# Own banks for the last three steps of layer 1, filler products in the last step of layer 0, logit products in two halves

**Trace summary.** How to read it: one execution, slowest core, us unless ns; L and a number is a source line. 1 busy time by engine, 2 the same in 40 slices (tenths; PEclk the granted TensorE clock), 3 DMA queues, 4 the chain that set the end, 5 groups by cost and what they waited for, 6 DMA issues and landing times. The chain is left out here.

```text
span 4091.0 us, 80596 instructions
## 1 busy us (share of the span) xinstructions
PE 3043.2 (74%) x19219; PEld 2547.7 (62%) x19220; DVE 2103.6 (51%) x8183; ACT 1600.5 (39%) x3438; POOL 3004.6 (73%) x3200
## 2 busy tenths in 40 slices
PE   7888888888888888888836666666666666666666
PEld 6666666666666666666636656666656565666665
DVE  6777777777777777777743222222222222222222
ACT  5565555556565555555612211212121212111111
POOL 3777777777777777777737777777777777777776
PEclk9999999999999999999968887888888878888888
DMA  7555555555545454555544444444444444444443
GB/s 232 141 132 138 133 133 133 133 134 135 137 131 135 130 135 130 136 134 136 132 82 124 117 116 117 117 122 116 116 117 117 121 118 116 117 117 117 116 116 89
DMA packets 446504, 518.20 MB, mean 127 GB/s; under 512 B 198374, under 2 KB 346537, under 8 KB 446473
## 3 DMA queue, kind: packets, MB, share of 16 engines
q0 software_dynamic: 100032, 208.27, 21.9%
q1 hardware_dynamic: 265958, 268.01, 21.6%
q10 hardware_dynamic: 80482, 41.57, 3.6%
HBM read 470.23 MB, written 47.29 MB: 127 GB/s over the span
## 5 line engine op out<-in xcount | busy, mean ns | idle before, releaser
L1557 POOL DMA_INDIRECT rows<-x_table,src_idx x1563 | 1492.4, 955 | 530.9 <-issue 530.9
L761 POOL DMA_INDIRECT rows<-xl_table,src_idx x1563 | 1494.8, 956 | 478.4 <-issue 456.4
L845 PE MATMUL pA<-wmsg,edge_of 128*128 128x136 f32 x3126 | 407.0, 283 | 124.3 <-DVE edge_of L1238 122.7
L1579 PE MATMUL pA<-edge_of,dst_row 128*128 128x128 f32 x1568 | 303.5, 373 | 232.4 <-DMA rows<-x_table,src_idx 218.9
L980 ACT ACTIVATE relu_h<-ph 128x512 f32<-128x512 f32 x391 | 231.3, 597 | 618.8 <-PE ph L803 618.8
L845 PEld LDWEIGHTS pA<-wmsg,edge_of 128*128 128x128 f32 x3126 | 380.5, 190 | 135.1 <-issue 132.0
L1651 ACT ACTIVATE relu_h<-ph,b 128x128 f32<-128x128 f32 x196 | 72.0, 368 | 987.7 <-PE ph L1615 918.3
L1579 PEld LDWEIGHTS pA<-edge_of,dst_row 128*128 128x128 f32 x1568 | 282.5, 279 | 248.0 <-issue 247.4
L1579 PE MATMUL pT<-node_of,dst_row 128*128 128x128 f32 x1558 | 293.5, 366 | 188.8 <-DMA rows<-x_table,src_idx 184.3
L803 PE MATMUL ph<-node_of,xr_win 128*128 128x512 f32 (+1 forms) x782 | 411.7, 652 | 9.3 <-issue 6.5
L1035 ACT ACTIVATE node_of<-dst_row,first_node 128x1024 f32<-128x1024 int32 x196 | 405.6, 2069 | 1.5 <-DVE first_node L1149 1.5
(11 more groups left out here) (197 smaller groups left out, 5463.2 us busy)
## 6 DMA issues: line engine op xcount, KB each, us to landing
dst_row<-in_dst SPq DMA_DIRECT2D x195, 513.0 KB
dst_row<-in_edge_attr SPq DMA_DIRECT2D x195, 512.0 KB
rows<-xl_table,src_idx POOLq DMA_INDIRECT x1563
rows<-x_table,src_idx POOLq DMA_INDIRECT x1563
sums_table<-win ACTq DMA_DIRECT2D x196, 68.0 KB
xr_win<-xr_table SPq DMA_DIRECT2D x196, 64.0 KB
relu_h<-x_table SPq DMA_DIRECT2D x196, 64.0 KB
out_x<-relu_h ACTq DMA_DIRECT2D x196, 64.0 KB
```

Of the source, the lines that this page charges most:

```text
L761: pool.indirect_dma_start(rows[s][:, t, 0:DW], None, xl_table[:, :], bass.IndirectOffsetOnAxis(ap=src_idx[s][:, t:t + 1], axis=0))\
L845: ins = pe.matmul(pA[k][:, 0:WC], edge_of[k][:, t, :], w[:, t, :], start=(t == 0), stop=(t == tiles(g) - 1))
L1557: pool.indirect_dma_start(rows[s][:, t, 0:D], None, x1_table[:, :], bass.IndirectOffsetOnAxis(ap=src_idx[s][:, t:t + 1], axis=0))\
L1579: ins = pe.matmul(bank, m[:, t, :], one_hot[:, t, :], start=(k == 0 and t == 0), stop=(k == 1 and t == n - 1))
```

**Timings so far.**

| | before |
|---|---|
| time, median of 3 runs | 4083.47 us (4081.91 to 4086.42) |
| the profiled execution: own time | 4092.8 us |
| the profiled execution: span | 4091.0 us |
| mean granted TensorE clock | 0.891 |
| busy: PE, DVE, ACT, POOL | 3043.2, 2103.6, 1600.5, 3004.6 us |
| layer 0, first and last gather start | 76.8 and 2047.0 us |
| layer 1, first and last gather start | 2102.8 and 4070.4 us |

**Computes.**

```python
def _L0_gnn_ref(x, edge_index, W_l, W_r, att, bias, ln_gamma, ln_beta):      # 200000 edges, 12500 nodes
    ...
    xl = (x @ W_l).reshape(N, HEADS, C)
    xr = (x @ W_r).reshape(N, HEADS, C)
    h = xl[src] + xr[dst]
    e = jnp.einsum('ehc,hc->eh', jax.nn.leaky_relu(h, NEG_SLOPE), att)
    emax = jax.ops.segment_max(e, dst, num_segments=N)
    ...
    p = jnp.exp(e - emax[dst])
    denom = jax.ops.segment_sum(p, dst, num_segments=N)
    alpha = p / denom[dst]
    msg = alpha[:, :, None] * xl[src]
    out = jax.ops.segment_sum(msg, dst, num_segments=N).reshape(N, HID) + bias
    out = out + x
    ...                                                                       # layer norm of out
def _L1_gnn_ref(node_feat, edge_feat, src, dst, W1, b1, W2, b2):
    ...
    m = node_feat[src] + edge_feat
    neigh = jax.ops.segment_sum(m, dst, num_segments=node_feat.shape[0])
    h = 2.0 * node_feat + neigh
    h = h @ W1 + b1
    h = jnp.where(h > 0, h, 0.01 * h)
    return h @ W2 + b2
x = _layernorm(x + _L0_gnn_ref(x, edge_index, L0_gnn_W_l, ...), axis=-1)
x = _layernorm(x + _L1_gnn_ref(x, edge_attr_128, src, dst, L1_gnn_W1, ...), axis=-1)
```

**Modification.** It does the following.

- Layer 0: the logit products of a group are issued as tiles 0 to 3 ahead of the message sums and tiles 4 to 7 behind them; the row of node numbers for the edge one-hots moves from the bank of the logits to another bank, with two waits of VectorE on the merges that use that bank.
- In the last step of layer 0, TensorE does four and five products of the identity with itself, whose results are not used.
- ScalarE loads its registers for the last merges, and for the left-over windows of layer 1, earlier.
- Layer 1: one more round of the loop is written out. In the last steps the attribute products of the sums come ahead of the wait for the gathered rows, the last two windows have output banks of their own, the last three have output buffers of their own and are stored by SP, and VectorE takes statistics in another order.

```diff
-def walk(eng, tag, groups, step, back, extra=0, wants=()):
-    loops = (groups - back) // U
+def walk(eng, tag, groups, step, back, extra=0, wants=(), unrolled=0):
+    loops = (groups - back) // U - unrolled
     pool = []
...
         weights = by_head(pT1[:, 2 * P:2 * P + H * T])
-        near_row = pT2[:, T * NA:T * NA + P]
+        near_row = ph[1][:, 3 * T // 4, :]
         pick = pA[1][0:1, 256:256 + WC]
...
-                def attend(g):
-                    if g.at_least(1):
+                def attend(g, half):
+                    out_t = logit_all[:, 0:tiles(g) * NA].rearrange("p (h t) -> p t h", t=tiles(g))
+                    if half == 0 and g.at_least(1):
                         pe.wait_ge(S("logits_made"), g.times(1, 0))
-                    out_t = logit_all[:, 0:tiles(g) * NA].rearrange("p (h t) -> p t h", t=tiles(g))
-                    for t in range(tiles(g)):
-                        if t % 4 == 0:
-                            pe.wait_ge(S("relu_ready"), g.times(2, 1 + t // 4))
+                    if 4 * half < tiles(g):
+                        pe.wait_ge(S("relu_ready"), g.times(2, 1 + half))
+                    for t in range(4 * half, min(4 * half + 4, tiles(g))):
                         ins = pe.matmul(out_t[:, t, :], relu_h[0][:, t, :], att_heads[:, :], start=(t == 0), stop=(t == tiles(g) - 1))
-                    ins.then_inc(S("products_ready"), 1)
+                        if t == tiles(g) - 1:
+                            ins.then_inc(S("products_ready"), 1)
...
+                def keep_going(n):
+                    for _ in range(n):
+                        pe.matmul(ph[0][:, 0, :], ident[:, :], ident[:, :], start=True, stop=True)
                 def step(g, near):
...
                         pe.transpose(pT1[0:H, P:2 * P], run_h[:, :, 0], ident[:, :]).then_inc(S("ends_across"), 1)
+                    if more and not beyond:
+                        keep_going(4)
                     if beyond:
...
                           .then_inc(S("carry_back"), 1)
+                    if more and not beyond:
+                        keep_going(5)
                     if merge_phase(g) == 2:
                         merge_combine(merge_of(g), 0)
+                    if beyond:
+                        attend(g + 1, 0)
                     if g.at_least(1):
...
                     if beyond:
-                        attend(g + 1)
+                        attend(g + 1, 1)
                         act.load([home], homes[0:1, 0:1])
+                        act.load(last_homes, homes[0:1, spots - LAST:spots])
                     if later:
...
+                last_homes = act_last[:] = [act.alloc_register(f"act_home{k}") for k in range(LAST)]
                 sweep(act, groups, step, spans)
-                last_homes = act_last[:] = [act.alloc_register(f"act_home{k}") for k in range(LAST)]
-                act.load(last_homes, homes[0:1, spots - LAST:spots])
                 act.reg_add(n_out, n_out, 16)
...
                         first_of(g + 2)
+                    if merge_phase(g) == 1:
+                        v.wait_ge(S("m_b_normed"), merge_of(g).times(1, 1))
+                    if not more:
+                        v.wait_ge(S("m_residual"), merge_of(g).times(1, 2))
                     if g.at_least(1):
...
+        last = groups - 1
         def in_range(g, n):
             return g.j is not None or 0 <= g.c < n
+        def tail_place(k):
+            return -1 if k.j is not None else k.c - (windows - TAIL)
+        def out_bank_of(k):
+            return banks[tail_place(k) - 1] if tail_place(k) >= 1 else out_bank
+        def out_slot_of(k):
+            return out_slot[2 + tail_place(k)] if tail_place(k) >= 0 else out_slot[k.c % 2]
...
                 walk(sp, "sp1", groups, step, BACK, EXTRA, [(starts, 1, 2, windows)])
+                tail_starts = [sp.alloc_register(f"sp_tail{k}") for k in range(TAIL)]
+                sp.load(tail_starts, starts[0:1, windows - TAIL:windows])
+                for k in range(windows - TAIL, windows):
+                    wait_alone(sp, sp_waits, S("normed"), k + 2)
+                    wait_alone(sp, sp_waits, S("rows_out"), 16 * k + 32)
+                    sp.dma_start(out_rows(sp, tail_starts[k - windows + TAIL]), out_slot_of(Group(None, k)))\
+                      .then_inc(S("rows_out"), 16)
...
-                def visit(bank, s, one_hot, n):
-                    for k, m in enumerate((attr[s], rows[s][:, :, 0:D])):
+                def visit(bank, s, one_hot, n, parts=(0, 1)):
+                    for k in parts:
+                        m = rows[s][:, :, 0:D] if k else attr[s]
                         for t in range(n):
...
-                def sum_group(g, span):
+                def attr_landed(g):
+                    wait_alone(pe, pe_waits, S(f"attr_in{g.c % U}"), g.use(16, 16 if tiles(g) == T else 16 * len(shares_of_last)))
+                def sum_further(g, span):
                     s = g.c % U
...
-                    wait_alone(pe, pe_waits, S(f"attr_in{s}"), g.use(16, 16 if tiles(g) == T else 16 * len(shares_of_last)))
                     wait_alone(pe, pe_waits, S(f"gathered1{s}"), g.use(16 * T, 16 * tiles(g)))
                     further_windows(pe, n, span, further)
+                def bank_and_marks(g):
                     pe.wait_ge(S("added"), g.times(1, 1))
                     pe.wait_ge(S("edge_made"), g.times(1, 1))
+                def sum_group(g, span):
+                    s = g.c % U
+                    attr_landed(g)
+                    sum_further(g, span)
+                    bank_and_marks(g)
                     visit(banks[s], s, edge_buf[s], tiles(g)).then_inc(S("neigh_summed"), 1)
...
+                def sum_attr(g):
+                    s = g.c % U
+                    attr_landed(g)
+                    bank_and_marks(g)
+                    visit(banks[s], s, edge_buf[s], tiles(g), (0,))
+                def sum_rows(g, span):
+                    s = g.c % U
+                    sum_further(g, span)
+                    visit(banks[s], s, edge_buf[s], tiles(g), (1,)).then_inc(S("neigh_summed"), 1)
                     pe.wait_ge(S("act_made"), k.times(1, 2))
-                    pe.wait_ge(S("normed"), k.times(1, 1))
-                    product_down(h_slot[k.c % 2], x1_slot[k.c % U]).then_inc(S("x1_used"), 1)
+                    if tail_place(k) >= 1:
+                        pe.wait_ge(S("added"), U + k.c - 1)
+                    else:
+                        pe.wait_ge(S("normed"), k.times(1, 1))
+                    product_down(h_slot[k.c % 2], x1_slot[k.c % U], out_bank_of(k)).then_inc(S("x1_used"), 1)
                 def step(g, near):
-                    for stage, lag in ((across, 0), (up, 1), (down, 2)):
-                        if in_range(g + -lag, windows):
-                            stage(g + -lag)
-                    if in_range(g, groups):
-                        sum_group(g, near(0, g))
-                walk(pe, "pe1", groups, step, BACK, EXTRA, [(spans, 2, 0, groups)])
+                    if g.j is None and g.c == last - 1:
+                        sum_attr(g)
+                        across(g)
+                        up(g + -1)
+                        down(g + -2)
+                        sum_rows(g, near(0, g))
+                        down(g + -1)
+                    elif g.j is None and g.c == last:
+                        across(g)
+                        sum_attr(g)
+                        up(g + -1)
+                        sum_rows(g, near(0, g))
+                    else:
+                        for stage, lag in ((across, 0), (up, 1), (down, 2)):
+                            if in_range(g + -lag, windows):
+                                stage(g + -lag)
+                        if in_range(g, groups):
+                            sum_group(g, near(0, g))
+                walk(pe, "pe1", groups, step, BACK, EXTRA, [(spans, 2, 0, groups)], 1)
...
+                def take_root(k):
+                    act.wait_ge(S("f_var"), k.times(1, 1))
+                    root(stat[k.c % 2][:, 0, :], "f_std")
                 def finish(k, start):
                     st = stat[k.c % 2][:, 0, :]
-                    act.wait_ge(S("f_var"), k.times(1, 1))
-                    root(st, "f_std")
-                    act.wait_ge(S("rows_out"), k.times(16, 16))
+                    if tail_place(k) < 0:
+                        act.wait_ge(S("rows_out"), k.times(16, 16))
                     act.wait_ge(S("f_offset"), k.times(1, 1))
-                    scale(out_slot[k.c % 2], st, "normed")
-                    wait_alone(act, act_waits, S("normed"), k.times(1, 2))
-                    wait_alone(act, act_waits, S("rows_out"), k.times(16, 32))
-                    act.dma_start(out_rows(start), out_slot[k.c % 2]).then_inc(S("rows_out"), 16)
+                    scale(out_slot_of(k), out_bank_of(k), st, "normed")
+                    if tail_place(k) < 0:
```

(73 more changed lines are left out.)

**Predicted.** GpSimd's row gathers were taken to bound both layers, so only the drains could shorten: 1.2 us in layer 0, 5.5 in layer 1 and 0.5 for an early load, 7.2 us, from 4083.5 to 4076.3 us, range 4071.5 to 4081.5.

**Outcome.** About level: a run takes 0.1% less time than it did.

| | before | after |
|---|---|---|
| time, median of 40 runs each | 4082.72 us (4080.37 to 4086.42) | 4078.62 us (4076.28 to 4081.78) |
| ratio, 95% interval | | 0.999 [0.9985, 0.9995] |
| the profiled execution: own time, span | 4092.8, 4091.0 us | 4077.9, 4076.1 us |
| mean granted TensorE clock | 0.891 | 0.884 |
| busy: PE, DVE, ACT, POOL | 3043.2, 2103.6, 1600.5, 3004.6 us | 3083.4, 2098.8, 1600.2, 2993.9 us |

What follows compares the result with a forecast made beforehand.

Steps and rivals of the forecast that it cites:

- GpSimd's gather chain sets both layers: Both layers: 1563 row gathers each, 0.955 us busy and about 0.3 us of issue apiece, bound the time and stay untouched.
- The feared stall of the code written out behind layer 1's loop: Layer 1: peeled code stalls on its first pass, helping make 4086 us; chance of over 0.2% slower 0.04.
- Attribute products ahead of the rows: End of layer 1: group 194's attribute sums run before its rows land, so the following add comes about 2.9 us sooner.
- Statistics taken behind the last add: End of layer 1: window 193's statistics after the next add bring the last add from 4080.56 to about 4076.3 us.
- A bank for each of the last windows: End of layer 1: the last down product no longer waits 2.25 us for a scale; roughly 6.4 us of chain remains.
- The whole of layer 1: Layer 1's drain: last store issued near 4082.7 instead of 4088.17 us, 5.5 us sooner; the early load may add 0.5.
- the early load of a span: Layer 1: loading the left-over span early may add 0.5 us of gain.
- Filler products and a register load moved forward: End of layer 0: fillers keep the clock up, giving up to 1.5 us; the load off ScalarE's end gives perhaps 0.7.
- Two halves of the logit products: Layer 0's steady step: splitting them around the sums moves work inside a step GpSimd sets, 0 us.
- the new wait at the end: End of layer 0: VectorE's new wait on the residual product takes back about 1 us.
- layer 0's part, put at 1.2 us: End of layer 0: net gain of about 1.2 us from filler products and moved register load, less VectorE's new wait.

**Why the prediction was right in its sign and 3 us too large.**

The forecast was 7.2 us less, from 4083.5 to 4076.3 us. Measured were 4.1 us less (2.0 to 6.1), 4078.6 us, which lies within the stated range of 4071.5 to 4081.5. The main cause of the measured gain is layer 1's drain, the stretch from its last gather to the end. With layer 1's part alone the kernel took 4077.14 us against 4082.41, 5.3 us less. The drain took 20.6, 20.3, 18.7 and 18.7 us in the four traces with the old code of layer 1, and 14.0, 14.7, 14.8 and 15.9 us in the four with the new code unaltered, 4.7 us less on average. The single pair of before and after, 20.6 and 14.0, overstates it.

**GpSimd's gather chain sets both layers.** This was right. From first to last gather, layer 0 took 1966.4 us with the change, 1966.0 with layer 1's part alone and 1966.3 with all but the halves. In the steady step TensorE's wait for the one-hots fell from 122.7 us to 1.6 and the one for the gathers rose from 125.4 us to 171.6, and the gathers came no sooner. The feared stall of the code written out behind layer 1's loop doesn't show either: its gathers took 1962.2 us with that code and 1962.2 without, each in one trace of the same chip.

**Attribute products ahead of the rows: 2.9 us forecast.** Putting them back behind the rows cost 3.05 us of time. The traces give less. The sums of group 194 ended 6.0, 5.0, 3.3 and 3.3 us after the last gather's start with the old code and 1.6, 2.2, 2.4 and 3.2 us with the new, 2.0 us sooner on average. The size depends on the clock. With the old code TensorE had waited 3.85 and 2.21 us ahead of the first half of these sums, which then took 3.75 and 3.64 us (granted clock 0.50 and 0.52, the level of 1.2 GHz). In the other two traces it had waited 1.44 and 1.28 us, and the same products took 2.02 us at 2.4 GHz (granted clock 1.00 in the first of them). The Trainium skill, TensorE: Matmul & The Clock Gate, HAM oscillation — how this bites in real kernels, describes this shape: products that follow a wait for a transfer start at the low clock, at every tile. Here two traces of four agree, and in the other two group 194 started at the full clock. The forecast read its 2.9 us from a trace of the slow kind.

**Statistics taken behind the last add: 1.4 us forecast** (the 4.3 us by which the last add was to come sooner, less the 2.9). This term was too large. From the end of group 194's sums to the last add it took 4.2 to 4.3 us in the four traces with the old code and 3.6 to 3.8 in the four with the new, 0.6 us less. No run changed the order of the statistics alone.

**A bank for each of the last windows: 7.6 us from last add to last store were to become 6.4.** They became 6.3 in all four traces with the new code. The other three traces of the old code have 8.3, so the chain gained 1.8 us on average. Sharing one bank again made it 8.0 us in the trace and 2.0 us in time. The whole of layer 1 was put at 5.5 us and 0.5 us for the early load of a span, 6.0 together; measured alone it was 5.3 us, and 4.7 in the traces. No run shows the 0.5 us by itself.

**Filler products and a register load moved forward: 1.5 and 0.7 us.** Both alone gave 2.2 us of time (4087.58 against 4089.81 us). The traces give 1.4 us for the filler products and about 0.5 us for the load, as the table below shows. It cuts the time between the layers at the first product of the last merge inside the steps and at the instruction that opens the last group's one-hots (`dst_rel`); us in each trace:

| layer 0 has | last gather to merge | merge to `dst_rel` | `dst_rel` to layer 1's first gather |
|---|---|---|---|
| none of the three | 12.2, 12.1 | 14.8, 14.8 | 28.8, 28.8 |
| filler products and load | 13.3, 13.6 | 13.4, 13.4 | 28.3, 28.4 |
| halves | 12.5 | 17.8 | 28.9 |
| halves and load | 13.3 | 17.8 | 28.7 |
| all three, merge at the full clock | 12.2, 12.2 | 14.3, 14.3 | 28.3, 28.3 |
| all three, merge at the low clock | 12.3, 11.8 | 15.3, 15.1 | 28.2, 28.2 |

The first column differs by 1.8 us, but not by kernel: it is long where both the products of group 194's rows and those of its target rows ran at the low clock.

**Two halves of the logit products: 0 us in a steady step, and 1 us for the new wait at the end.** The 0 us was right. At the end, where the filler products run and the merge is at the full clock, the price is the 1.0 us that was forecast (14.3 against 13.4 us). It is this wait:

```profile
2055.50 0.70 PE L600 MATMUL ph<-sums,ident 128*128 128x256 f32 x2
...
2056.47 1.03 PE L600 MATMUL ph<-sums,ident 128*128 128x256 f32 x4
...
2069.84 0.16 DVE L1249 TENSOR_TENSOR dst_rel<-dst_near,firsts 128x3 f32<-128x3 int32 x1 [0.89 <-PE ph L600]
```

These lines are from the kernel with one output bank in layer 1 and all of layer 0's part. The row of node numbers had to leave the logits' bank, and it went to the bank of the merge's residual products, so that VectorE must wait for them before it makes the last one-hots. The Trainium skill, PSUM — Partial Sum Buffer, PSUM bank collisions raise a hardware error, asks for such a guard by bank and quadrant and not by address; no run here shows a collision.

The forecast missed two conditions of this price. The first is the merge's clock. In the trace of the whole change the merge ran low:

```profile
2056.47 0.90 PE L600 MATMUL ph<-sums,ident 128*128 128x256 f32 x2
2057.16 1.06 PE L600 MATMUL ph<-bias,ident 128*128 128x256 f32 x2
2058.01 1.91 PE L600 MATMUL ph<-sums,ident 128*128 128x256 f32 x4
```

There, and in the trace with layer 0's part alone, the sums of group 194 started 10.8 and 10.6 us behind the merge's first product, where every other trace has 9.8, also the one without halves whose merge ran low. Logit products of the next group now stand between the merge and the sums of group 193, which start 2.4 us behind the merge's first product instead of 1.8. At the full clock that delay is absorbed before the sums of group 194; at the low one it is not. The second condition is the filler products. Without them the halves cost 3.0 us (17.8 against 14.8 us): the residual products took 1.22 and 1.06 us instead of 0.70 and 0.59, and the wait was 2.26 us. With the halves alone the kernel took 4093.11 us against 4089.81, 3.3 us more.

So layer 0's part, put at 1.2 us, gave 1.0 us where the merge ran at the full clock and 0.1 to 0.3 us where it ran low, counted from the merge to layer 1's first gather (43.6 us in both traces of the old code; 42.6, 42.6, 43.5 and 43.3 with the change). With layer 1's 4.7 us that makes 4.8 to 5.7 us, and 4.1 (2.0 to 6.1) were measured. The terms that were too large are, in the traces, the attribute products (2.0 us for 2.9), the statistics (0.6 for 1.4) and, where the merge runs low, the net of layer 0.

The times of the parts can't settle more than that. Layer 1's part (-5.3), filler and load (-2.2) and the halves (+3.3) add up to -4.2 us, close to the 4.1 measured, but layer 1's part and the whole of layer 0's part (-1.4) add up to -6.7; the first agreement is luck. The whole change without the halves took 4075.01 us, 3.6 us less than with them, of which the traces explain 1.0 to 1.9. How often the merge runs low in each kernel would need more traces; it did in two of the six with halves and in one of the four without.

**What to carry to other kernels.**

Where one engine's chain sets the time, price a reordering in the drain, not in the steady step: there the engine that had slack becomes the critical one, and work that was moved into an idle gap stands ahead of what the end waits for. When a buffer has to move to make a reordering legal, look at who else uses its new bank, and cost that wait at the clock which the neighbouring products will have, not at the full one. And where the clock alternates, read the stretch from several traces before it becomes a term of a sum: the same code took 3.75 or 2.02 us here. Work that needs no late data, taken ahead of the wait for it, is the safe part: putting it back cost 3 us of time.

**What the runs showed of the hardware.**

- TensorE's clock near the end of a kernel is not a constant of the code. With the same layer 1 code as after, the time from the last gather's start to the end was 14.0, 14.7, 14.8 and 15.9 us in four traces; the row products of group 194 took 2.05, 1.95, 2.82 and 3.78 us. With the code of before it was 20.6, 20.3, 18.7 and 18.7 us in four, with 3.75, 3.64, 2.02 and 2.02 us for the attribute products.
- Nine products whose results nobody reads held the clock across a gap: the granted clock was 1.00 over it and behind it in the trace of the whole change, and 0.50 behind it in the traces of before and of the halves alone. The sixteen records behind them took 2.09 us in each of the six traces with them, and 3.51, 3.52, 3.96 and 3.96 us in the four without.
- Chips differ by 7 us on the same kernel (medians of before 4082.4 and 4082.6 us on two, 4089.8 on a third), more than this change is worth, so ratios on one chip are the ones to go by.
